# Two transformer blocks on one core: attention 0 and cell reordered by batch, routing pieces ahead of the scores in their units

**Profiler page.** One profiled execution on the slowest core, in us unless ns is written; L12 is line 12 of the kernel. 1 busy time (PEld: TensorE's weight loads), 2 busy tenths in 40 slices (PEclk: granted clock), 3 DMA queues, 4 the chain that ended last, 5 costly groups with the idle time before them and its releaser, 6 DMA issues.

```text
span 208.9 us, 2327 instructions
## 1 busy us (share of the span) xinstructions
PE 165.1 (79%) x669; PEld 99.2 (47%) x669; DVE 130.4 (62%) x414; ACT 109.0 (52%) x196; POOL 65.3 (31%) x87
## 2 busy tenths in 40 slices
PE   0938992059951797999988977889999998999993
PEld 0414471024321346755545444243676666576781
DVE  6895899943138267877677743622596876556651
ACT  2635588347831533877774474252446534656441
POOL 6670923461424002422220002004153414424220
PEclk9985588558997695799999999555999999999999
DMA  5797300000000000000000000000000000000001
GB/s 183 220 334 187 106 2 0 2 2 3 0 0 2 0 0 0 0 0 3 0 0 0 3 0 2 0 2 0 3 0 0 0 0 3 0 0 32 18 0 50
DMA packets 4559, 6.03 MB, mean 29 GB/s; under 512 B 412, under 2 KB 3268, under 8 KB 4548
## 3 DMA queue, kind: packets, MB, share of 16 engines
q1 hardware_dynamic: 3984, 5.47, 8.7%
q10 hardware_dynamic: 564, 0.43, 0.7%
HBM read 5.37 MB, written 0.52 MB: 28 GB/s over the span
## 4 chain that ended last, share of the span: by engine, by line
PE 60%; DVE 27%; ACT 5%; issue 4%; DMA 1%; POOL 0%; DVEq 0%; ACTq 0%
PE bank L956 4%; PE bank L1094 4%; DVE nmax L1329 4%; DVE stats L1150 4%; PE bank L1079 4%; PE bank L1008 3%; PE bank L1080 3%; PE bank L906 3%; PE bank L988 3%; PE bank L1081 3%; PE bank L1005 3%; PE bank L1096 3%; PE bank L1095 3%; PE bank L824 3%; DVE a_n L1161 3%
## 5 line engine op out<-in xcount | busy, mean ns | idle before, releaser
L569 POOL TENSOR_TENSOR pair<-early,pair 128x512 fp32r<-128x512 f32 x16 | 20.5, 1283 | 46.5 <-ACT pair L774 46.5
L1417 DVE SCALAR_TENSOR_TENSOR pair<-bank,pair 128x512 fp32r<-128x512 f32 x32 | 21.6, 689 | 21.1 <-ACT pair L781 20.9
L1329 DVE TENSOR_REDUCE nmax<-bank 128x2 f32<-128x308 f32 x64 | 26.7, 470 | 8.7 <-PE bank L956 8.4
L749 ACT ACTIVATE prob<-bank 128x512 f32<-128x512 f32 x40 | 23.3, 599 | 16.3 <-PE bank L988 16.1
L774 ACT ACTIVATE pair<-early 128x512 fp32r<-128x512 f32 x16 | 10.1, 632 | 25.3 <-DVE early L1413 25.3
L824 PE MATMUL bank<-ident,a_n 128*128 128x128 f32 x40 | 8.1, 338 | 18.1 <-DVE a_n L1161 16.7
L956 PE MATMUL bank<-pair,q_s 97*128 97x308 f32 x64 | 20.4, 388 | 2.4 <-DVE nmax L1329 1.3
L484 POOL TENSOR_TENSOR rstd<-vare,m_half 128x4 f32<-128x4 f32 x10 | 11.0, 1099 | 35.2 <-DVE vare L1155 28.1
L781 ACT ACTIVATE pair<-bank 128x512 fp32r<-128x512 f32 x32 | 18.7, 595 | 5.3 <-PE bank L1081 4.3
L495 POOL TENSOR_TENSOR w_l<-w_s,w_h 128x512 fp32r<-128x512 f32 x8 | 10.2, 1275 | 35.2 <-DVE nm_part L1340 26.4
L988 PE MATMUL bank<-q_s,pair 112*128 112x512 f32 x40 | 18.8, 482 | 0.1
(11 more groups left out here) (214 smaller groups left out, 322.2 us busy)
## 6 DMA issues: line engine op xcount, KB each, us to landing
w_s<-in_w SPq DMA_DIRECT2D x1, 1024.0 KB, 7.0
prob<-in_w SPq DMA_DIRECT2D x1, 1024.0 KB, 12.4
x_t<-in_x SPq DMA_DIRECT2D x2, 256.0 KB, 3.1
wf_s<-in_w_ffn SPq DMA_DIRECT2D x1, 512.0 KB, 5.3
row<-in_rows SPq DMA_DIRECT2D x1, 452.0 KB, 4.0
wc_s<-in_w_ctx ACTq DMA_DIRECT2D x1, 256.0 KB, 3.8
out_x<-x SPq DMA_DIRECT2D x1, 256.0 KB, 2.1
out_x<-x SPq DMA_DIRECT2D x2, 128.0 KB, 1.8
```

The source lines that it names most:

```text
L569: pool.tensor_tensor(ec_l[:, n % NEC], ec[:, n % NEC], ec_h[:, n % NEC].bitcast(F32), ALU.subtract).then_inc(ec_lo, 1)
L749: nc.scalar.activation(prob[:, u % NPR], bank[ST[u % 3]][:], ACT.Exp).then_inc(prob_ready, 1)
L1329: dve.tensor_reduce(nmax[:, b, q, j, g:g + 2], item_bank("score", n)[:, 0:2 * TK].rearrange("p (h k) -> p h k", k=TK), AX.X, ALU.max, nega ...
L1417: dve.scalar_tensor_tensor(out=hid_l[:, g % NH], in0=bank[RING[g % 4]][:], scalar=0.0, in1=hid_h[:, g % NH].bitcast(F32), op0=ALU.max, op1 ...
```

**Old kernel.**

| | us |
|---|---|
| median of 3 runs (lowest to highest) | 211.48 (211.44 to 211.64) |
| the profiled execution | 210.78 |
| its span | 208.9 |
| busy: PE, DVE | 165.1 (79%), 130.4 (62%) |
| busy: ACT, POOL | 109.0 (52%), 65.3 (31%) |
| PE's weight loads (beside PE) | 99.2 (47%) |

**Reference program.**

```python
x = x + xattn0(layernorm(x), ctx)   # linear attention
x = x + cell(layernorm(x))          # gated cell over the 2 batches as 2 steps
x = x + xattn1(layernorm(x), ctx)   # 16 heads of 8, softmax over 154 keys, mask
x = x + experts(layernorm(x))       # top 2 of 8 experts
# xattn0: Q=elu(a@Wq.T+bq)+1, K likewise, V; num=Q@(K^T V), den=Q*sum(K)+1e-6
#         layernorm(a + (num/den)@Wo.T + bo) * gamma + beta
# cell:   f,i=sigmoid, g=tanh of x_t and c; c=f*c+i*g; h=tanh(x@wo.T + c_final@uo.T + bo)
# experts: relu(x@W1[e]+b1[e])@W2[e]+b2[e], times the softmax weight of e
```

**Modification.**

- PE: per batch context, turn, queries, state, numerator, project in a new order (helpers `context`, `turn_a`, `queries`, `state`, with the code of before). A new `addends` puts bo and a_n into banks 4 and 5 by two products; `project` adds to them.
- POOL: no bo additions; beta additions after the first denominator; norms in the order LN_R 0, LN_X1 0, LN_R 1, LN_X1 1, ahead of L526.
- DVE: stats and centring read the bank; batch 0 goes through x1 and its norm before batch 1's residual; the zeroing and padding of v_a and v_b (`values_pad`) stands after the first cell; LN_X2 by batch.
- ACT: copies, exponentials, keys and norms in the same batch order; four of eight `weight_hi` and pick_e after h.
- SP: the row of biases in two loads, key and value rows first.
- Cell: in step 1 the cell's products come first and z's add to them.
- Units: new numbers for the pieces, the piece ahead of pv and items, two items in every unit and one more before unit 0, the last maximum not before unit 33, spreads in units 39, 41 and 43, with bank 5 for all of batch 0. `ec` lies over the keys of batch 0.

The core of the diff:

```diff
-UNIT_PE = {1: (0, T_NORM0), 3: (0, T_NORM1), 4: (0, T_NORM2), 5: (0, T_NORM3), 7: (0, T_TURN), 9: (0, T_PROJ),
-   11: (1, T_NORM0), 13: (0, T_IN), 15: (0, T_GATE), 17: (0, T_COMB), 18: (1, T_NORM1), 21: (1, T_NORM2)}
-UNIT_ACT = {8: (0, T_PROJ), 13: (0, T_IN), 15: (0, T_GATE), 18: (0, T_COMB)}
-UNIT_DVE = {1: (0, T_NORM0), 3: (0, T_NORM1), 4: (0, T_NORM2), 5: (0, T_NORM3), 9: (0, T_PROJ), 11: (1, T_NORM0),
-12: (0, T_IN), 15: (0, T_GATE), 16: (0, T_PICK), 18: (1, T_NORM1), 21: (1, T_NORM2)}
+UNIT_PE = {0: (0, T_NORM0), 1: (0, T_NORM1), 2: (0, T_NORM2), 5: (0, T_NORM3), 6: (0, T_TURN), 8: (0, T_PROJ),
+   10: (1, T_NORM0), 13: (0, T_IN), 14: (0, T_GATE), 16: (1, T_NORM1), 18: (0, T_COMB), 21: (1, T_NORM2)}
+UNIT_ACT = {6: (0, T_PROJ), 13: (0, T_IN), 15: (0, T_GATE), 18: (0, T_COMB)}
+UNIT_DVE = {0: (0, T_NORM0), 1: (0, T_NORM1), 2: (0, T_NORM2), 5: (0, T_NORM3), 8: (0, T_PROJ), 10: (1, T_NORM0),
+12: (0, T_IN), 14: (0, T_GATE), 15: (0, T_PICK), 16: (1, T_NORM1), 21: (1, T_NORM2)}
+UNIT_SPREAD = {19: 0, 21: 1, 23: 2}
...
-hid_h, hid_l = pair[:, 0:NH], pair[:, NH:2 * NH]
-ec_h, ec_l = pair[:, 2 * NH:2 * NH + NEC], pair[:, 2 * NH + NEC:]
+ec_h, ec_l = pair[:, 0:NEC], pair[:, NEC:2 * NEC]
+hid_h, hid_l = pair[:, 2 * NEC:2 * NEC + NH], pair[:, 2 * NEC + NH:]
...
-ALONE = ITEMS.index(("max", 0)) + 6
-PER_UNIT = (3, 2, 2, 2, 2)
+LAST_MAX = UNITS_ALL - HG - 3
+ALONE = ITEMS.index(("max", 0)) + 7
+PER_UNIT = (2, 2, 2, 2, 2)
...
-return min(len(ITEMS), ALONE + a * sum(PER_UNIT) + sum(PER_UNIT[:i]))
+return min(len(ITEMS) - (u < LAST_MAX), ALONE + a * sum(PER_UNIT) + sum(PER_UNIT[:i]))
...
-return XP[1][1] if n < 2 or n >= E else XP[0][1]
+return XP[n // E][1]
...
-sp.dma_start(row[:], rows.partition_broadcast(P)).then_inc(ld_row, 16)
+sp.dma_start(row[:, R_BK0:N_ROWS], rows[R_BK0:N_ROWS].partition_broadcast(P)).then_inc(ld_row_k, 16)
 sp.dma_start(w0_s[:], w_l0).then_inc(ld_w0, 16)
+sp.dma_start(row[:, 0:R_BK0], rows[0:R_BK0].partition_broadcast(P)).then_inc(ld_row, 16)
...
 pool.wait_ge(ld_row, 16)
+pool.wait_ge(den_ready, 1)
 for b in range(NB):
-    pool.wait_ge(ld_x[b], 16)
     add_rows(x_beta, x_t, R_BETA, b, x_beta_ready)
-
-for b in range(NB):
-    pool.wait_ge(a_ready, b + 1)
-    pool.wait_ge(a_ready_act, b + 1)
-    add_rows(y_t, a_n, R_BO0, b, a_bo_ready)
+rstd_of(LN_R, 0)
+rstd_of(LN_X1, 0)
+rstd_of(LN_R, 1)
+rstd_of(LN_X1, 1)
...
-act.wait_ge(hot_ready, 1)
-nc.scalar.activation(pick_e[:], hot[:].rearrange("p (e o) -> p e o", o=1).broadcast_to([3 * E, E, P]),
-                     ACT.Copy).then_inc(pick_ready, 1)
-normalise(LN_X, 0, lambda b, j: x_t[:, b, j], a_n, a_ready_act)
 act.wait_ge(ld_ctx, 32)
...
+normalise(LN_X, 0, lambda b, j: x_t[:, b, j], a_n, a_ready_act)
+copy_out(bank[6][:], a_f[:, 0], a_tr, 1, a_f_ready)
 normalise(LN_X, 1, lambda b, j: x_t[:, b, j], a_n, a_ready_act)
+key_exp(0)
+act.wait_ge(k1_mm, 1)
+act.wait_ge(bq0_ready, 1)
+nc.scalar.activation(k_hl[:, 0], bank[5][:, 0:NB * TKP], ACT.Identity, bias=bk1_q[:],
+                     scale=1.0).then_inc(k_hi, 1)
+query_exp(0)
+copy_out(bank[7][:], a_f[:, 1], a_tr, 2, a_f_ready)
+values_out(0)
+denominator(0)
+key_exp(1)
+query_exp(1)
+act.wait_ge(k_lo, 1)
...
+denominator(1)
 act.wait_ge(ld_mask, 16)
 act.wait_ge(mask_pad, 1)
 act.wait_ge(k_ones, 1)
 masked = mask_u[:].rearrange("o b (q k) -> o b q k", q=1).broadcast_to([1, NB, HQ, TKP])
 nc.scalar.activation(k_f[ROW_ONE:ROWS_SCORE], masked, ACT.Copy, scale=MASKED).then_inc(kf_ready, 1)
...
-for g in range(HG):
+
+def keys_of(g):
...
-act.wait_ge(r_ready, 2)
-normalise(LN_R, 1, lambda b, j: y_t[:, b, j], y_t, y_ready, 0)
-for b in range(NB):
-    normalise(LN_X1, b, lambda b, j: x1[:, b, j], z_n, z_ready_act)
-    if b == 0:
-        copy_out(bank[6][:], z_f[:, 0], z_tr, 1, z_f_ready)
-
+
+keys_of(0)
+keys_of(1)
+keys_of(2)
+normalise(LN_X1, 0, lambda b, j: x1[:, b, j], z_n, z_ready_act)
+copy_out(bank[6][:], z_f[:, 0], z_tr, 1, z_f_ready)
+keys_of(3)
+act.wait_ge(ld_wf, 16)
+nc.scalar.activation(uo_half[:], wf_s[:, 7 * P:8 * P], ACT.Copy, scale=0.5).then_inc(uo_ready, 1)
...
-        if step == 0 and g == 2:
-            copy_out(bank[7][:], z_f[:, 1], z_tr, 2, z_f_ready)
...
-        for k in range(8):
+        normalise(LN_X1, 1, lambda b, j: x1[:, b, j], z_n, z_ready_act)
+        copy_out(bank[7][:], z_f[:, 1], z_tr, 2, z_f_ready)
+        for k in range(4):
             weight_hi(k)
...
+for k in range(4, 8):
+    weight_hi(k)
+act.wait_ge(hot_ready, 1)
+nc.scalar.activation(pick_e[:], hot[:].rearrange("p (e o) -> p e o", o=1).broadcast_to([3 * E, E, P]),
+                     ACT.Copy).then_inc(pick_ready, 1)
...
+    m, late = divmod(u - LAG - 1, HG + 1)
+    if late == HG and m >= 0:
+        group_out(m)
     if 0 <= u < UNITS_ALL:
         exps(u)
+    if u - UPB in UNIT_ACT:
+        tail(*UNIT_ACT[u - UPB])
+    if u - UPB in UNIT_SPREAD:
+        scaled_hi(UNIT_SPREAD[u - UPB])
     if u < UNITS_ALL:
         for i in items_after(u):
             if i >= FIRST:
                 item(i)
-    m, late = divmod(u - LAG - 1, HG + 1)
-    if late == HG and m >= 0:
-        group_out(m)
-    if u - UPB in UNIT_ACT:
-        tail(*UNIT_ACT[u - UPB])
-    if u in (UNITS_ALL, UNITS_ALL + 2):
-        scaled_hi((u - UNITS_ALL) // 2)
...
+def addends(b):
+
+    pe.wait_ge(kv0_ready, b + 1)
+    pe.wait_ge(ld_row, 16)
+    pe.wait_ge(ones_ready, 1)
+    bo = row[0:1, R_BO0:R_BO0 + P].rearrange("p (o d) -> p o d", o=1).broadcast_to([1, NJ, P])
+    pe.matmul(bank[4 + b][:], ones_r[:], bo, start=True, stop=False)
+    pe.matmul(bank[4 + b][:], ident[:], a_n[:, b].rearrange("p j d -> p (j d)"), start=False, stop=False)
+
 def numerator(b):
     pe.wait_ge(kv0_ready, b + 1)
     pe.wait_ge(q0_ready, b + 1)
...
     pe.wait_ge(u_ready, b + 1)
     for j in range(NJ):
         last = pe.matmul(bank[4 + b][:, j * P:(j + 1) * P], u_f[:, b, j * P:(j + 1) * P],
-                         w0_s[:, P:2 * P], start=True, stop=True)
+                         w0_s[:, P:2 * P], start=False, stop=j == NJ - 1)
...
+context(0, False)
+context(0, True)
+pe.wait_ge(wk_scaled, 1)
+pe.matmul(bank[5][:, 0:NB * TKP], wc_s[:, 3 * P:4 * P], ctx_t[:], start=True, stop=True)
+pe.wait_ge(ld_col, 16)
+pe.wait_ge(consts_ready, 3)
+pe.transpose(bank[5][0:E * HC, T - P:T], col[:, C_B1:C_B1 + E * HC], ident[:]).then_inc(k1_mm, 1)
+turn_a(0)
+context(1, False)
+queries(0)
+context(1, True)
+turn_a(1)
+state(0)
+queries(1)
...
+addends(0)
+state(1)
+keys_picked()
+project(0)
 numerator(1)
-project(0)
-
-pe.wait_ge(ld_wf, 16)
-pe.wait_ge(ld_col, 16)
+addends(1)
+gate_constants()
+project(1)
+turn_z(0)
+pe.wait_ge(gate_c_ready, 1)
+pe.wait_ge(kf_ready, 1 + len(K_PAIRS))
+pe.wait_ge(z_f_ready, 1)
...
+    pe.matmul(bank[g][:], wf_s[:, g * P:(g + 1) * P], z_f[:, 0], start=True, stop=True)\
+      .then_inc(gates_mm, 1)
+pe.wait_ge(gates_act, 1)
+pe.matmul(bank[0][:], wf_s[:, 6 * P:7 * P], z_f[:, 0], start=True, stop=False)
+turn_z(1)
 pe.wait_ge(cell_ready, 1)
...
+    pe.matmul(bank[3 + g][:], wf_s[:, (3 + g) * P:(4 + g) * P], cell[:, 0], start=True, stop=False)
+pe.wait_ge(z_f_ready, 2)
+for g in range(3):
+    pe.matmul(bank[3 + g][:], wf_s[:, g * P:(g + 1) * P], z_f[:, 1], start=False, stop=True)\
       .then_inc(gates_mm, 1)
+pe.wait_ge(gates_act, 2)
+pe.matmul(bank[1][:], wf_s[:, 6 * P:7 * P], z_f[:, 1], start=True, stop=False)
...
-    pe.wait_ge(*((ec_ready, n) if n else (o_normed, HQ + 2)))
-    if n == 2:
-        pe.wait_ge(o_ev_ready, NB * HQ)
+    if n:
+        pe.wait_ge(ec_ready, n)
+    else:
+        wait_item(LAST[XP[0][1]])
...
...
 for u in range(-1, UNITS_ALL + LAG):
     if 0 <= u < UNITS_ALL:
         st(u)
+    if u - UPB in UNIT_PE:
+        tail(*UNIT_PE[u - UPB])
+    if u - UPB in UNIT_SPREAD:
+        comb_spread(UNIT_SPREAD[u - UPB])
     if u >= LAG:
         pv(u - LAG)
     if u < UNITS_ALL:
         for i in items_after(u):
             item(i)
-    if u - UPB in UNIT_PE:
-        tail(*UNIT_PE[u - UPB])
-    if u in (UNITS_ALL, UNITS_ALL + 2):
-        comb_spread((u - UNITS_ALL) // 2)
 for c in range(HC):
     up(0, c)
 tail(1, T_NORM3)
-comb_spread(2)
 for n in range(NB * E):
     for i in range(2 * HC):
         if (n, i) in TAIL_PE:
...
...
 def residual(b):
     dve.wait_ge(att0_mm, b + 1)
-    dve.wait_ge(a_bo_ready, b + 1)
-    dve.tensor_tensor(y_t[:, b], by_tile(bank[4 + b][:]), y_t[:, b], ALU.add).then_inc(r_ready, 1)
-    dve.wait_ge(r_ready, b + 1)
-    ln_stats(LN_R, b, y_t[:, b])
...
+    ln_stats(LN_R, b, by_tile(bank[4 + b][:]))
+
+def centred(b):
+    for j in range(NJ):
+        last = dve.scalar_tensor_tensor(out=r_t[:, b, j], in0=by_tile(bank[4 + b][:])[:, j],
+                                        scalar=mv[:, LN_R, b, j, 0:1], in1=gamma[:, j],
+                                        op0=ALU.subtract, op1=ALU.mult)
+    link(last)
...
-for b in range(NB):
+
+ln_apply(LN_X, 0, x_t, a_n, NJ_DVE).then_inc(a_ready, 1)
+dve.wait_ge(ld_row_k, 16)
+keys_values(0)
```

(45 more changed lines are left out.)

226 lines of the change are left out of this document (83 added, 143 removed).

**Estimate beforehand.** Before the experts, chains of dependent waits were taken to bound the kernel; the experts are PE's own work. Gains 3.7 + 1.1 + 0 + 4.4 = 9.2 from 210.78 give 201.6, 202.3 as median; 8-in-10 range 196.5 to 208.

**After the run.** Change in run time: -4.8%.

| | before | changed |
|---|---|---|
| median of the runs, us | 211.56 (211.44 to 212.62, 4 runs) | 201.49 (200.62 to 202.57, 4 runs) |
| profiled execution, us (span) | 210.78 (208.9) | 200.62 (198.8) |
| first scores product, us | 75.19 | 74.39 |
| unit 0 / 20 / 30, us | 81.89 / 104.92 / 123.05 | 81.48 / 103.33 / 119.94 |
| first product of the experts, us | 144.33 | 135.67 |

The ratio of the changed kernel to the one before is 0.9516, 95% interval 0.9456 to 0.9576: 10.1 us between the medians. The forecast was 202.3. The total fits; its terms do not. Split at the events of the table, the 10.05 us by which the trace is shorter are: 0.80 up to the first scores (forecast 4.8), -0.39 from there to unit 0, 1.18 over units 0 to 19 (forecast 0), **7.07 from unit 20 to the experts (forecast 4.4)** and 1.39 in the experts (forecast 0).

What follows compares the result with a forecast made beforehand.

Steps and rivals of the forecast that it cites:

- Batch order, up to the first cell: First stage: batch 0 goes straight on, z turned near 34 us instead of 43.42, first cell at 46.5 to 47.
- The lock term: First stage: DVE's two-input steps wait for POOL's subtractions L526 on the shared port; 3 us taken, ends 0 and 4.9.
- From the first to the second cell: Cell, step 1: six products follow the first cell instead of three, 2.7 us more; second cell at 55.5 us, now 59.24.
- up to 2.5 us more if the idle time before them drops the clock: Cell, step 1: extra cost of the six products should idle time at about 42 to 46 us lower PE's clock.
- LN_X2: Second norm by batch: only the addition stands before batch 0's apply, not batch 1's stats; gain 1.1 us.
- Units 0 to 19: Second attention: one more maximum before unit 0, fewer items a group; sum nothing, ends -1 and +1.5.
- Units 20 to the experts: Routing: projection in unit 28, experts 35 us after unit 20 against 40.4; gain 4.4 us, ends 1 and 8.5.
- With the low clock the rest of PE's queue ... ends at 34.1, plus 0.9: Routing's last leg: PE's N2, spreads and pv at low clock, 0.9 lost in first products, experts at 35.
- the first rival: Routing: the clock stays up, experts start at 32 to 33 us, about 199 us in all; chance 0.17.
- Experts: Experts' stage: one spread product of 0.3 us leaves; nothing taken as gain.
- New waits in stage one: Rival: lock costs 4.9 and low clock holds, stage one gives 2; routing gives 2; 207.5 us; chance 0.15.
- Slower: Rival: routing pieces ahead of pv and scores wait a round trip each, PE loses the clock; 214 us; chance 0.07.

Runs made afterwards that it cites:

- w1_early: The changed kernel with POOL's four subtractions for w1 put before the rstd of LN_R of batch 0; 194.38 us, ratio 0.9153.
- nums_old: The changed kernel with the earlier unit numbers for the pieces, spreads and places in the unit as changed; 206.24 us, ratio 0.9707.
- fill: The changed kernel with the output gate's product of step 0 done five times, four unread, subtractions left in place; 196.84 us, ratio 0.9272.
- s1_hot: s1_only plus six unread PE products ahead of waits of batch 0's routing; 205.0 us, ratio 0.9822.
- s1_only: The changed kernel with its units' part undone, so only the new first stage remains; 209.42 us, ratio 0.9874.
- tail_last: The changed kernel with the routing piece behind pv and the items in its unit, as before; 203.58 us, ratio 0.9576.

**Why the forecast came out right.**

The time, 202.3 against 201.49, and its sign were right; that the number is so close is luck. Errors of opposite sign hide in it: the first stage gave 4.0 us less than forecast, units 20 to the experts 2.7 more, the units before them 0.8 and the experts 1.4 more.

**Batch order, up to the first cell: right in this trace.** The turn of z was forecast near 34 us (33.84), the second reciprocal at 22.8 (22.50), the first cell at 46.5 to 47 (47.01). The lock term, 3 us between ends of 0 and 4.9, measured 3.2 against w1_early. The four steps ran beside L535 as said, at 1.13, 1.25 each and 1.75 us. With the gate products at the high clock, as in nums_old's trace, the first cell came 3 us earlier, so the agreement at 47 us also took an execution with the low clock that I had assumed.

**From the first to the second cell: under-priced.** Forecast 55.5 us, measured 57.49, gain 1.75 instead of 3.7. The step "up to 2.5 us more if the idle time before them drops the clock" was named, but the value taken left it out. It came: 4.68 instead of 2.84 us for the products. And a step was missing: weight_lo (L505, 53.82 us) lies beside the second cell, which takes 1.63 us, against 0.69 in w1_early, where the cell is over before weight_lo begins. The two are one chain: in fill, with POOL's order as changed and the clock up, the cell is over before it too. I had weighed POOL's move for the first cell and for LN_X2's norm only.

**LN_X2: right in itself, lost around it.** From the addition to the first apply it is 3.43 us, against 4.38 before: 0.95, forecast 1.1. But from the second cell to that addition it is 4.33 us instead of 2.79, since the h products run at the low clock, behind PE's 2.46 us gap. I priced no step of PE behind the second cell.

**Units 0 to 19: small, and on the good side**, 0.8 us from the first scores to unit 20 within ends of -1 and 1.5. Why was not looked into.

**Units 20 to the experts: the pieces came when forecast, one term wrong.** The order's walk held up to the first spread product (28.98 against 28.4 us). The failing step is "With the low clock the rest of PE's queue ... ends at 34.1, plus 0.9": the clock was 1.00. s1_hot prices that at 4.0 us. The forecast gave order alone 4.4, and it was 3.2: 7.1 from s1_only to the changed kernel, less 4.0. Two sums of the walk do not come out either. The maxima, splittings, norms and x3 that it lists make 14.6 us, not 17.5, and DVE was busy 12.98 of 16.61 us between units 20 and 30, so that it is not full there. And the five steps behind the last norm at 20 make 25.95, not 26.7. That the projection came at 12.55 all the same bears out the order, not the premise that DVE fills these units.

The high clock was the first rival, given 0.17: its stretch came out as it said (32 to 33; 32.34), and its time, 199, did not because the first stage gave so little. I argued against it that the combine chain leaves PE 2.3 us of work in 4. I had not looked at the stretches ahead of it: in s1_only the clock fell at 128.5 us, ahead of the combine weights' turn (132.87) and behind a stretch in which PE was busy 2.59 of 4 us, which the new order fills (3.59 of 4 in the changed kernel, 124 to 128).

**Experts: taken as nothing, 1.4 us.** Their first products ran at the low clock before and do not now (s1_hot, the old order with the clock up, has 1.3 of the 1.4); this is the routing's clock once more, past the line at which the forecast stopped counting.

**The other rivals.** New waits in stage one: that half came true (its forecast gain there was 2, measured 0.8, from the two causes it named, the lock and the low clock through the cell's products), its routing half not. Slower, for pieces in front of pv that wait a round trip each: the waits were 0.92 and 0.65 us and lie in place of waits that were there before; tail_last shows the opposite sign, 2.1 us by medians for being first.

Not settled: how often the clock stays up in the routing of the kernel before. One of its executions beside s1_hot took 207.65 us at a mean clock of 0.892, so that it may at times. And no run undid weight_lo alone; its 0.94 us rests on the comparison of rows. Of the four pieces of the units' change only three were undone alone; the spreads' new places and banks were not.

**What to carry to other kernels.**

Where the granted clock changes within a program, price a gap on TensorE twice: its own length, and what it does to the products behind it. Here POOL's subtractions cost 3.2 us and the clock behind them as much again, and seven unread products under waits gave 2.2 us back in the trace, 2.9 by medians; look for such a gap ahead of every group that runs slower than its twin elsewhere in the trace. When work on GpSimd is moved, list the two-input VectorE steps beside its new place for every instruction that moves with it, the later ones too, and put it under a reciprocal or a wait instead. In an interleaved loop ask first at which unit a chain's piece can run, and only then how many side items go into a unit: the first was worth 5.2 us from the first scores to the experts here, the second 1.7, which the medians of the whole did not show. Compare such pieces over their own stage, from an event behind the one that varies. And take both ends of a leg from the same view: here a start in the chain and a start in the timeline of the same product lie 1 us apart.

**What the runs showed of the chip that I had not expected.**

The clock of one and the same instruction sequence falls in different microseconds in different executions. nums_old has the changed kernel's first stage, and its gate products ran at the high clock:

```profile
35.59 2.81 PE L946 MATMUL bank<-q,wf_s 128*128 128x512 f32 x6 [0.78 <-ACT q L603]
```

against 5.24 us at 35.68 in the changed kernel's profile. Its first cell came at 44.06 us instead of 47.01, with the subtractions in place. g_i had then finished (0.68 us) before POOL began, so even the lock cost less. So one profile's first stage is no measure of a change of 2 us there; w1_early and fill are told apart from that by their intervals, which don't touch that of the changed kernel.

The Trainium skill (SBUF — State Buffer, "SBUF: two separate sides") says that the lock is held for the whole instruction. The rows agree. POOL's four subtractions begin at 40.98, 42.21, 43.88 and 45.15 us and the last ends at 46.46; the four VectorE steps begin at 41.67, 42.83, 43.99 and 45.26, each in the course of one subtraction. Each ends just behind that one (the applies by 0.14 us, the two steps of 512 columns by 0.55), so each waited for one instruction, and none for all four. The second subtraction, taken up beside g_i, is itself 0.4 us longer than the others (1.71 against 1.27 to 1.31). The price follows from these times: 4.79 us from g_i's start to the end of the last subtraction and 0.55 behind it are 5.34, less the 2.11 that the steps take in w1_early, so 3.2 and not 4.9.
